# The last graph attention of a graph kernel, done as dense products over stored edge counts

**Trace summary.** One profiled execution on the slowest core, in us unless ns is written; L12 is line 12 of the kernel. 1 busy time (PEld: TensorE's weight loads), 2 busy tenths in 40 slices (PEclk: granted clock), 3 DMA queues, 4 the chain that ended last, 5 costly groups with the idle time before them and its releaser, 6 DMA issues.

```text
span 5604.7 us, 87245 instructions
## 1 busy us (share of the span) xinstructions
PE 4357.9 (78%) x22438; PEld 3508.1 (63%) x22438; DVE 2835.3 (51%) x9111; ACT 1971.7 (35%) x4346; POOL 1722.1 (31%) x1965
## 2 busy tenths in 40 slices
PE   3666798995887889898989894777877557777773
PEld 1111487884666669797979794666666446666663
DVE  5889411225777641414141416666666665555555
ACT  3999522321000033343433341343333213334331
POOL 2435500002777600000000001545455224444541
PEclk7555799997878689999999997666666666666665
DMA  4333344122333503131313131222222212222223
GB/s 121 84 84 89 79 130 135 51 82 66 104 104 104 94 23 118 39 116 37 117 39 116 35 109 42 66 65 68 63 67 67 39 51 65 66 64 65 66 63 46
DMA packets 247210, 425.76 MB, mean 76 GB/s; under 512 B 71984, under 2 KB 179345, under 8 KB 246795
## 3 DMA queue, kind: packets, MB, share of 16 engines
q0 software_dynamic: 82464, 186.42, 14.0%
q1 hardware_dynamic: 153672, 229.56, 12.5%
q10 hardware_dynamic: 10784, 6.46, 0.5%
HBM read 345.07 MB, written 77.19 MB: 75 GB/s over the span
## 4 chain that ended last, share of the span: by engine, by line
PE 43%; issue 14%; DVE 12%; DMA 7%; POOL 6%; SPq 3%; DVEq 2%; ACT 2%; ACTq 1%; POOLq 0%
PE psO L1096 13%; POOL ARENA L171 6%; DMA ARENA<-source_rows,SLOT 6%; PE psO L1091 5%; PE psO L672 5%; PE psE L1055 3%; PE psO L228 2%; PE psE L655 1%; SPq L975 1%; PE psO L1100 1%; DMA adjacency_blocks<-ARENA 1%; PE psE L1066 1%; PE psL L1060 1%; PE psX L1060 1%; SPq L976 1%
## 5 line engine op out<-in xcount | busy, mean ns | idle before, releaser
L171 POOL DMA_INDIRECT ARENA<-source_rows,SLOT x1392 | 1384.6, 995 | 1754.1 <-issue 1015.3
L1096 PE MATMUL psO<-ACCR,AFR 128*128 128x256 f32 x3125 | 764.7, 287 | 0.0
L1129 DVE SCALAR_TENSOR_TENSOR H<-psO,st,H 128x256 f32<-128x256 f32 x175 | 84.6, 484 | 1006.8 <-PE psO L1100 788.9
L1096 PEld LDWEIGHTS psO<-ACCR,AFR 128*128 128x128 f32 x3125 | 587.4, 188 | 4.8 <-issue 1.7
L1091 PE MATMUL psO<-ACC,ARENA 128*128 128x257 f32 (+1 forms) x2500 | 546.3, 381 | 17.5 <-ACT ARENA L1005 17.5
L1005 ACT CAST AFR<-ARENA 128x3200 fp32r<-128x3200 uint16 x125 | 358.2, 2869 | 538.0 <-PE psO L1100 538.0
L1091 PEld LDWEIGHTS psO<-ACC,ARENA 128*128 128x128 f32 x2500 | 475.0, 190 | 87.7 <-ACT ARENA L1005 22.3
L228 PE MATMUL psO<-ARENA,OHW 128*128 128x256 f32 x928 | 350.0, 514 | 170.4 <-DVE ATT L202 169.0
L292 POOL COPY OH<-X 128x256 f32 (+1 forms) x25 | 10.3, 414 | 1473.8 <-DVEq L1684 1447.0
L1096 PE MATMUL psO<-RECR,AFR 128*128 128x256 f32 x1750 | 417.6, 281 | 0.0
L588 DVE SCALAR_TENSOR_TENSOR W1S<-W1S,gs,psO 128x65 f32<-128x65 f32 (+1 forms) x1160 | 310.5, 317 | 197.2 <-PE psO L672 112.4
(11 more groups left out here) (379 smaller groups left out, 7625.0 us busy)
## 6 DMA issues: line engine op xcount, KB each, us to landing
ARENA<-adjacency_blocks SPq DMA_DIRECT2D x150, 800.0 KB, 4.3
adjacency_slots<-ARENA SPq DMA_DIRECT2D x405, 100.0 KB, 1.8
ARENA<-source_rows,SLOT POOLq DMA_INDIRECT x1392, 2.8
ARENA<-adjacency_slots SPq DMA_DIRECT2D x200, 100.0 KB, 1.9
adjacency_blocks<-ARENA SPq DMA_DIRECT2D x25, 800.0 KB, 3.6
source_rows<-ACC SPq DMA_DIRECT2D x10, 642.5 KB
ACC<-edge_pairs POOLq DMA_DIRECT2D x257, 2.0 KB, 1.9
REC<-edge_records POOLq DMA_DIRECT2D x232, 8.0 KB, 2.1
```

Source lines behind the costliest of these rows:

```text
L171: pool.indirect_dma_start(G[:, s, c, 0:width], None, table[:, :], bass.IndirectOffsetOnAxis(ap=SLOT[:, s, c:c + 1], axis=0))\
L1096: nc.tensor.matmul(psO[:, n % 2, 0:F], AFR[:, n % 2, s, :], rows, start=(s == 0 and part == 0), stop=False)
```

**Starting point.**

| What | us |
|---|---|
| Median of three runs | 5606.98 (5603.27 to 5607.28) |
| The profiled execution, its own time | 5606.93 |
| Its span in the trace | 5604.7 |
| PE, DVE, ACT, POOL busy over the span | 4357.9, 2835.3, 1971.7, 1722.1 |

**Reference program.**

```python
def _gat(x, src, dst, W, a_src, a_dst, b, heads, ch, concat):
    h = (x @ W).reshape(n, heads, ch)
    es = (h * a_src).sum(-1)
    ed = (h * a_dst).sum(-1)
    e = leaky_relu(es[src] + ed[dst], 0.2)
    m = segment_max(e, dst)
    w = exp(e - m[dst])
    den = segment_sum(w, dst)
    msg = h[src] * (w / den[dst])[:, :, None]
    return segment_sum(msg, dst) + b

out = _gat(h, src, dst, W2, a2_src, a2_dst, b2, 1, 256, False)
x   = layernorm(x + out)
```

**Patch.** The second attention (`g2`) no longer walks the edges. For each block of destinations its count table is loaded again; VectorE takes the largest source score that reaches each destination (`largest`) and from it the shift of the exponent (`shifts`), ScalarE and VectorE form the score of every pair of source and destination (`exponents`, `larger`), ScalarE exponentiates them (`powers`), VectorE clamps them to 1 and multiplies by the counts (`weights`), and TensorE sums 25 products of 128x128 weights with 128x257 rows. VectorE's order per block is the scores, the clamped weights of this block, then the largest scores of the block after next. For this the tables are stored in source order, by a VectorE copy per block in the first convolution (`packed`). The store of the row table, the gathers and the steps on the whole array after them go for `g2`; the first attention keeps its form. Small set-up steps, the end of the list of VectorE's constants and counters of semaphores are left out below.

```diff
                     for ended in ([t - 1] if t else []) + ([t] if t == NB - 1 else []):
-                        sp.wait_ge(sem(f"counts_loaded{ended % 2}"), 128 * (ended // 2 + 1))
+                        sp.wait_ge(sem("block_packed"), ended + 1)
                         sp.dma_start(blocks[ended, :, :], AU[:, ended % 2, :, :].rearrange("p w k -> p (w k)"))\
                           .then_inc(sem(f"block_stored{ended % 2}"), 16)
...
                 wide = AF if layer is None else AFR
-                nc.scalar.copy(wide[:, n % 2, :, :].rearrange("p s (w k) -> p w s k", w=8),
-                               AU[:, n % 2, :, :].rearrange("p w (s k) -> p w s k", k=AW)).then_inc(sem("counts_wide"), 1)
+                if v == 0:
+                    nc.scalar.copy(wide[:, n % 2, :, :].rearrange("p s (w k) -> p w s k", w=8),
+                                   AU[:, n % 2, :, :].rearrange("p w (s k) -> p w s k", k=AW))\
+                        .then_inc(sem("counts_wide"), 1)
+                else:
+                    nc.scalar.copy(wide[:, n % 2, :, :].rearrange("p s d -> p (s d)"),
+                                   AU[:, n % 2, :, :].rearrange("p w k -> p (w k)")).then_inc(sem("counts_wide"), 1)
...
+            def packed(t):
+                dve.wait_ge(sem("counts_wide"), t + 1)
+                nc.vector.tensor_copy(AU[:, t % 2, :, :].rearrange("p w k -> p (w k)"),
+                                      AF[:, t % 2, :, :].rearrange("p s d -> p (s d)")).then_inc(sem("block_packed"), 1)
+
             for t in range(NB):
                 n = v * NB + t
+                if v == 0 and t in (8, 16):
+                    packed(t // 8 - 1)
...
                 dve.wait_ge(sem("rows_ready"), n + 1)
+                if v == 0 and t + 2 < NB:
+                    packed(t + 2)
                 if layer is None:
...
+        NEAR = [spare[:, k * 4 * AK:(k + 1) * 4 * AK].bitcast(U16) for k in range(3)] \
+            + [flat_rec[:, 0:4 * AK].bitcast(U16)]
...
+        WGT = ARENA[:, 0:3 * NB * P].rearrange("p (a s d) -> p a s d", a=3, s=NB)
+        TOP = [OH[:, k, :] for k in range(3)]
+        SPREAD = OH[:, 4:6, :].rearrange("p k f -> p (k f)")
+        FULL = [OHW[:, k, :] for k in range(2)]
...
+        FIVE = NB // 5
+
+        def head_sp(sp):
+            for b in range(NB):
+                if b >= 4:
+                    sp.wait_ge(sem("weights_ready"), 5 * (b - 3))
+                sp.dma_start(NEAR[b % 4].rearrange("p s d -> p (s d)"), blocks[b, :, :])\
+                  .then_inc(sem(f"near_loaded{b % 4}"), 16)
+
+        def head_pool(pool):
+            pool.tensor_tensor(X[:, :, :], X[:, :, :], VB[:, GB2, :].unsqueeze(1).broadcast_to([P, NB, F]), ALU.add)\
+                .then_inc(sem("rows_added"), 1)
+            pool.wait_ge(sem("rows_added"), 1)
+            for b in range(NB):
+                pool.wait_ge(sem("rows_evicted"), b + 1)
+                pool.tensor_tensor(X[:, b, :], X[:, b, :], H[:, b, :], ALU.add).then_inc(sem("rows_added"), 1)
+
+        def head_act(act):
+
+            def exponents(b):
+                act.wait_ge(sem("shift_rows"), b + 1)
+                since(act, "block_summed", b - 2)
+                nc.scalar.copy(FULL[b % 2], psE[:, b % 2, 0:P])
+                for k in range(5):
+                    for t in range(k * FIVE, (k + 1) * FIVE):
+                        last = nc.scalar.activation(WGT[:, b % 3, t, :], psE[:, b % 2, P:2 * P], ACT.Identity,
+                                                    bias=es_low[:, t:t + 1])
+                    last.then_inc(sem("low_ready"), 1)
+
+            def powers(b):
+                for k in range(5):
+                    act.wait_ge(sem("larger_ready"), 5 * b + k + 1)
+                    part = WGT[:, b % 3, k * FIVE:(k + 1) * FIVE, :].rearrange("p s d -> p (s d)")
+                    nc.scalar.activation(part, part, ACT.Exp).then_inc(sem("powers_ready"), 1)
+
+            def evicted(b):
+                act.wait_ge(sem("sums_inverted"), b + 1)
+                nc.scalar.activation(H[:, b, :], psO[:, b % 2, 0:F], ACT.Copy, scale=den[:, b:b + 1])\
+                    .then_inc(sem("rows_evicted"), 1)
+
+            act.wait_ge(sem("ends_ready"), 3)
+            exponents(0)
+            for b in range(NB):
+                powers(b)
+                if b >= 2:
+                    evicted(b - 2)
+                if b + 1 < NB:
+                    exponents(b + 1)
+            evicted(NB - 2)
+            evicted(NB - 1)
+
+        def head_pe(pe):
+
+            def turned(b):
+                pe.wait_ge(sem("top_ready"), b + 1)
+                since(pe, "shift_ready", b - 1)
+                for k in range(3):
+                    last = nc.tensor.transpose(psT[:, b % 2, k * P:(k + 1) * P], TOP[k], ident[:, :])
+                last.then_inc(sem("top_turned"), 1)
+
+            def shift_rows(b):
+                pe.wait_ge(sem("shift_ready"), b + 1)
+                since(pe, "low_ready", 5 * (b - 1))
+                nc.tensor.matmul(psE[:, b % 2, 0:2 * P], ones[:, :], SPREAD, start=True, stop=True)\
+                    .then_inc(sem("shift_rows"), 1)
+
...
+            turned(0)
+            shift_rows(0)
+            turned(1)
+            shift_rows(1)
+            for b in range(NB):
+                since(pe, "rows_evicted", b - 1)
+                for t in range(NB):
+                    if t % FIVE == 0:
+                        pe.wait_ge(sem("weights_ready"), 5 * b + t // FIVE + 1)
+                    if t == 5 and b + 2 < NB:
+                        turned(b + 2)
+                    if t == 20 and b + 2 < NB:
+                        shift_rows(b + 2)
+                    last = nc.tensor.matmul(psO[:, b % 2, 0:F + 1], WGT[:, b % 3, t, :], ACC[:, t, 0:F + 1],
+                                            start=(t == 0), stop=(t == NB - 1))
+                last.then_inc(sem("block_summed"), 1)
+
+        def head_dve(dve, ch):
+            ch.step(nc.vector.tensor_copy(es.unsqueeze(2), ACC[:, :, F:F + 1]))
+            nc.vector.memset(ACC[:, :, F:F + 1], 1.0)
+            nc.vector.tensor_reduce(ends[:, 0:1], es, AX.X, ALU.max)
+            ch.step(nc.vector.tensor_reduce(low_ends[:, 0:1], es, AX.X, ALU.min))
+            ch.step(nc.vector.tensor_scalar(ends[:, 1:2], low_ends[:, 0:1], -1.0, None, ALU.mult))
+            dve.sem_inc(sem("ends_ready"), 1)
...
+            ch.step(nc.vector.tensor_scalar(es_unit, es, ends[:, 0:1], inverse, ALU.subtract, ALU.mult))
+            ch.step(nc.vector.tensor_scalar(es_unit, es_unit, 1.0, None, ALU.add))
+            ch.step(nc.vector.tensor_tensor(shift, ends[:, 0:1], range2, ALU.subtract))
+            ch.step(nc.vector.tensor_scalar(ed_top.unsqueeze(2), ED[:, :, 0:1], shift, None, ALU.add))
+            dve.sem_inc(sem("ends_ready"), 1)
+
+            def largest(b):
+                near = NEAR[b % 4]
+                dve.wait_ge(sem(f"near_loaded{b % 4}"), 16 * (b // 4 + 1))
+                if b < LB:
+                    mine = near[:, b, :]
+                    loop = ident[:, :] if b < LB - 1 else LOOP_TAIL
+                    ch.step(nc.vector.tensor_tensor(mine, mine, loop, ALU.add))
+                start = ch.n
+                for t in range(NB):
+                    acc = TOP[t % 3]
+                    if t < 3:
+                        ins = nc.vector.tensor_scalar(acc, near[:, t, :], es_unit[:, t:t + 1], None, ALU.min)
+                    else:
+                        dve.wait_ge(sem("v_chain"), start + t - 2)
+                        ins = nc.vector.scalar_tensor_tensor(acc, near[:, t, :], es_unit[:, t:t + 1], acc,
+                                                             ALU.min, ALU.max)
+                    ins.then_inc(sem("v_chain"), 1)
+                    ch.n += 1
+                dve.wait_ge(sem("v_chain"), ch.n)
+                dve.sem_inc(sem("top_ready"), 1)
+
+            def shifts(b):
+                dve.wait_ge(sem("top_turned"), b + 1)
+                ch.step(nc.vector.tensor_reduce(top, psT[:, b % 2, 0:3 * P], AX.X, ALU.max))
+                ch.step(nc.vector.scalar_tensor_tensor(top, top, range2, ed_top[:, b:b + 1], ALU.mult, ALU.add))
+                ch.step(nc.vector.scalar_tensor_tensor(top, top, 0.2, top, ALU.mult, ALU.max))
+                ch.step(nc.vector.tensor_scalar(both, ed_both[:, b, :], top, None, ALU.subtract))
+                since(dve, "shift_rows", b)
+                nc.vector.tensor_scalar(SPREAD[:, 0:P], ident[:, :], both[:, 0:1], None, ALU.mult)
+                nc.vector.tensor_scalar(SPREAD[:, P:2 * P], ident[:, :], both[:, 1:2], None, ALU.mult)\
+                    .then_inc(sem("shift_ready"), 1)
+
+            def larger(b):
+                for k in range(5):
+                    dve.wait_ge(sem("low_ready"), 5 * b + k + 1)
+                    for t in range(k * FIVE, (k + 1) * FIVE):
+                        tile = WGT[:, b % 3, t, :]
```

(60 more changed lines are left out.)

**Effect.** The kernel now needs 8.6% less time.

The changed kernel takes 5125.57 us (median of four runs, 5123.61 to 5127.9) against 5607.13 us before (four runs as well): a ratio of 0.9141, 95% interval 0.9126 to 0.9157, so 481.6 us less. The profiled execution has a span of 5122.9 us.

What follows compares the result with a forecast made beforehand. The prediction took VectorE to bound the new last attention, a pipeline over 25 blocks replacing a loop of waits in which nothing was saturated. It summed 4545 + 550 + 30 + 35 = 5160 us, 8 times in 10 between 5065 and 5270.

Steps and rivals of the forecast that it cites:

- VectorE sets the pace of a block, not TensorE at 12 to 24 us or ScalarE at 14.5: Last attention, per block: VectorE needs 21 us, more than TensorE's 12 to about 24 or ScalarE's 14.5, so it sets the pace.
- the forecast's own 24 us: Last attention: TensorE's estimated time per block at the half clock, for 25 products of 257 columns with transposes.
- 22 us a block, 550 us in all: Last attention's pipeline: VectorE's 21 us plus perhaps 1 us of waits per block, over 25 blocks.
- The 50 instructions of 128x128: VectorE in each block of the last attention: 50 operations at 0.287 us each, 14.3 us.
- The five products of 640 elements: VectorE in each block of the last attention: five products at 0.8 us each, 4 us.
- the shifts, inverse and statistics: VectorE's smaller steps in each block of the last attention: about 2.5 us together.
- the 1 us allowed for waits: Last attention, each block: perhaps 1 us of waits on top of VectorE's 21 us.
- The dense stage ahead ends at 4545: Dense stage before the last attention: over at about 4545 us, as it still fills the stretch from 4500 to 4550.
- Filling costs about 30 us, the tail about 35: Ends of the last attention's pipeline: filling about 30 us, a shorter tail without whole-array division and sums about 35.
- The repacking in the first convolution costs nothing: First convolution: 25 repacking copies fall where VectorE is busy 35 of 200 us, off the path, so given nothing.
- The way to a slower time: TensorE's two waits per block for VectorE add up: Last attention: clock stays at half, three engines' waits add up, 44 us a block, ending about 5700; very unlikely, slower 0.02.

**Why the prediction was right, and where its terms were off.**

The forecast was 5160 us with a range of 5065 to 5270, faster almost for certain; measured were 5125.6 us. The main cause of the gain, outright: the edge walk with its gathers, 1039.2 us from the start of the last attention to the end, was replaced by a pipeline that VectorE alone paces, 542.0 us. That VectorE paces it is shown three ways: it is busy 98 of 100 us; with twelve of TensorE's 25 products per block left out the time stayed (5122.7 us); with twelve VectorE instructions per block left out it fell by 78 us to 5047.4, 0.263 us for each instruction.

- *VectorE sets the pace of a block, not TensorE at 12 to 24 us or ScalarE at 14.5.* Right. TensorE's granted clock was 0.85 in this stage, and TensorE was busy 71 to 73 of 100 us. With twelve products left out the clock fell to 0.72 to 0.76 and the time did not move. That the clock would not matter with all products in place is not shown: at half clock the forecast's own 24 us would be more than VectorE's 19.64.
- *22 us a block, 550 us in all.* Too much: 19.64 us a block, and 482 us from the first block's scores at 4612.6 to the last sum at 5094.8. The 50 instructions of 128x128 were priced at the mean of a similar row, 0.287 us (14.3 us); they took 12.9 us, 0.26 each. The five products of 640 elements took 3.7 us for 4 (the row used, 0.684 us for 514 elements, gives 4.3 in proportion), the shifts, inverse and statistics 2.8 for 2.5, and of the 1 us allowed for waits 0.2 was needed. This is the term that was mis-sized, by 68 us: 59 from the length of a block (25 x 2.36), the rest at the ends of the pipeline, where blocks lack some of the steps (the last but one is 13.0 us long).
- *The dense stage ahead ends at 4545.* This was the other wrong term: it ends 20 us later in the trace of before (VectorE's next instruction starts at 4565.5) and at 4580.9 in the changed kernel. It had been read off a 50 us stretch that the stage merely filled. It hid about half of the first error.
- *Filling costs about 30 us, the tail about 35.* 31.7 and 28.1. A quarter of the filling, 8 us, was VectorE held behind a GpSimd addition, which the forecast did not have. Shorter holds in the blocks add some 12 us: without GpSimd's additions the last attention took 521.9 us for 542.0.
- *The repacking in the first convolution costs nothing.* The runs speak against it without settling it. With the repacking undone, and ScalarE's reordering put back in every convolution, the kernel took 5108.2 us, 17 us less, though the two 95% intervals overlap. The copies were judged by how idle VectorE is where they stand, and there no cost shows. The difference lies in the first attention, whose code is unchanged: 999.0 to 1009.6 us in the five traces with the repacking, each with 13 pauses of VectorE ahead of one instruction (17 to 21 us in all), against 978.3 and 991.7 us in the two without, which have none there. What links the two stays open.
- *The way to a slower time: TensorE's two waits per block for VectorE add up.* TensorE does wait for VectorE, but in the steady blocks VectorE does not wait for TensorE in return, so the waits do not add up. With the largest scores put ahead of this block's weights, TensorE waited 109 us for its weights and the kernel took 5127.7 us, the same. So the part of the change that orders VectorE's work is worth nothing that these runs can measure.

Sum of the terms as measured: 4580.9 + 31.7 + 482.2 + 28.1 = 5122.9 us, the span. That the forecast came within 35 us is in part luck: a block priced too long and a start put too early have opposite signs.

**What to carry to other kernels.**

When an irregular walk is replaced by dense work, count the instructions of the engine that will be full and multiply them by their spacing when back to back, not by the mean duration of a row; here the other engines' waits cost nothing, because between filling and drain the full engine did not wait for them, and for the same reason the order of its own work made no difference. Look at the stages that the change does not touch as well: some 17 us seem to have gone in one of them. Once an engine is full, look for its instructions that last longer than their like: two rows of the same shape at 0.80 and 0.28 us pointed to 20 us.

**What the hardware showed that was not expected.**

A VectorE instruction can stand still while a GpSimd instruction runs. A copy of 25 elements per partition, 0.18 us with GpSimd's additions left out, lasted from 4580.91 to 4589.07 us beside a GpSimd addition that ran from 4575.35 to 4589.03; a multiplication of 128x128 took 0.80 us beside a 0.72 us addition and 0.29 without. It is not a slowdown in proportion: the instruction ends when GpSimd's does, within 0.1 us. Nor does it strike every instruction: beside the same long addition VectorE's instructions that read PSUM kept their 0.42 us. Without GpSimd's additions the last attention took 20 us less.

It goes the other way as well: at the end of the changed kernel, while VectorE multiplied weights by counts, an addition that elsewhere takes GpSimd 0.72 us took 3.05:

```profile
5080.90 3.76 DVE L1434 SCALAR_TENSOR_TENSOR ARENA<-ARENA,WL 128x640 f32<-128x640 f32 x5
...
5082.19 3.05 POOL L1288 TENSOR_TENSOR X<-X,H 128x256 f32<-128x256 f32 x1 [12.31 <-ACT H L1310]
```

It began at 5082.19 and ended at 5085.24, 0.6 us after VectorE's products were through (5084.66). The same addition takes 3.05 or 3.06 us in all five traces that have it. The Trainium skill, "SBUF — State Buffer", section "SBUF: two separate sides", says that VectorE and GpSimd share a pair of ports as an exclusive lock: a GpSimd instruction, or a VectorE instruction that uses two ports for one input or has two inputs in SBUF while GpSimd reads SBUF, holds it for the whole instruction if it starts first, and the other one fully blocks. By that rule these traces agree in the main: 8.16 us against 0.18 where GpSimd's addition started first, and 3.05 against 0.72 where VectorE's products, with two inputs in SBUF, did. Why the addition waited through the products behind the one then running as well, the rule does not say.

The granted TensorE clock in the last attention differed between the kernels without setting the time: 0.72 to 0.76 with 155 to 163 matrix instructions in 100 us (twelve products left out), 0.85 to 0.86 with 275 to 284 (the changed kernel), and 0.95 with 336 to 337 where the block was shortest. It is not the number of instructions alone that goes with it: the edge walk of before, with 3414 in 940 us or 363 in 100, was granted 0.65.
